# Stores of the down projection from ScalarE's queue, and a new order of rotation, state update and loads

### What is the reference?

```python
# attention: B=4, S=4096, D=2048, H=16 heads, HKV=4, DH=128, chunked
q, k = _rope(x @ wq.T), _rope(x @ wk.T); v = x @ wv.T
scores = einsum('bhid,bhjd->bhij', qi, ki) * diag
o = scores @ vi + (qi * q_dec) @ kv
kv = blk * kv + (ki * k_dec).T @ vi
x = _layernorm(x + o @ wo.T)
# ffn: E=8 experts, F=2048, top 1
expert_idx = argmax(x @ router_w); score = sigmoid(max(x @ router_w))
xs = x * score
h = silu(xs @ gate_w[e]) * (xs @ up_w[e]);  out = h @ down_w[e]     # e: the token's expert
shared = silu(x @ shared_gate_w) * (x @ shared_up_w) @ shared_down_w
x = _layernorm(x + out + shared)
```

### Which lines change?

It has three parts. ScalarE issues the stores of yst itself, six after each six copies, and SyncE no longer carries them; SyncE's load hs_load(0) then stands right behind the h loads. VectorE's step does scores' mask, rotation, state update, where it did mask, update, rotation. And loads are asked for ahead of stores: the residual's first two after the store of tiles 60 and 61, three quarters of hT's first group before the last h stores, the others in a new sequence; the last of the first weights (wkv[3]) comes in two pieces.

```diff
@@ -267,7 +267,7 @@
     s_own = sem("s_own")
     s_rtr = sem("s_rtr")
     s_part = [sem(f"s_part{i}") for i in range(4)]
-    s_wkb = sem("s_wkb")
+    s_wkb = [sem(f"s_wkb{i}") for i in range(2)]
     s_xw = [sem(f"s_xw{i}") for i in range(4)]
     s_xo = [sem(f"s_xo{i}") for i in range(4)]
     s_wq = [sem(f"s_wq{i}") for i in range(8)]
@@ -417,8 +417,8 @@
                 t.wait_ge(s_part[q], 16)
                 t.wait_ge(s_xw[q], 16)
                 for d0 in (0, 2):
-                    if q == 0 and d0 == 2:
-                        t.wait_ge(s_wkb, 16)
+                    if q in (0, 3) and d0 == 2:
+                        t.wait_ge(s_wkb[q // 3], 16)
                     for i in range(4):
                         b0 = i % 2 + 4 * (i // 2)
                         for d in (d0, d0 + 1):
@@ -968,7 +968,9 @@
                     v.wait_ge(pe_o, n - 1)
                 v.tensor_tensor(sT[n % 2][:, :], pb[n % 2][:, :], dgm[g % 2][:, :],
                                 ALU.mult).then_inc(dv_m, 1)
-                if n % 16 != 15:
+            if 1 <= s <= 64:
+                rope(s - 1)
+            if n >= 0 and n % 16 != 15:
                     v.wait_ge(pe_d, nupd(n) + 1)
                     v.wait_ge(ac_kv, n + 1)
                     if nupd(n) > 0:
@@ -980,8 +982,6 @@
                                                    pb[7][:, hh * 128:(hh + 1) * 128],
                                                    ALU.mult, ALU.add)
                     m.then_inc(dv_u, 1)
-            if 1 <= s <= 64:
-                rope(s - 1)
 
 
         def ln_small(i, r, base):
@@ -1425,13 +1425,20 @@
         for c in range(3):
             a.wait_ge(s_hst[c], 16 * 31)
         for j in range(8):
-            for m in range(12):
-                n = 512 if m < 11 else 256
-                sm_, cnt = pair_done(16 + j, m)
-                a.wait_ge(sm_, cnt)
-                if j >= 1:
-                    a.wait_ge(s_ys[m // 6], 96 * j)
-                a.copy(yst[m][:, 0:n], pb[m % 6][:, 0:n]).then_inc(ac_y, 1)
+            for p in range(2):
+                for m in range(6 * p, 6 * p + 6):
+                    n = 512 if m < 11 else 256
+                    sm_, cnt = pair_done(16 + j, m)
+                    a.wait_ge(sm_, cnt)
+                    if j >= 1:
+                        a.wait_ge(s_ys[p], 96 * j)
+                    a.copy(yst[m][:, 0:n], pb[m % 6][:, 0:n]).then_inc(ac_y, 1)
+                for m in range(6 * p, 6 * p + 6):
+                    n = 2 if m < 11 else 1
+                    a.wait_ge(ac_y, 12 * j + m + 1)
+                    a.dma_start(bass.AP(y_s, 2 * m * 128 * 2048 + j * 256,
+                                        [[2048, 128], [128 * 2048, n], [1, 256]]),
+                                ap(yst[m], 512, 0, [[256, n], [1, 256]])).then_inc(s_ys[p], 16)
 
         for i in range(16):
             r = i % 2
@@ -1459,10 +1466,13 @@
 
         g.dma_start(wkv[0][:, 0:2048], wkv_d.ap()[0, :, 0:2048]).then_inc(s_part[0], 16)
         g.dma_start(xw[0][:, :], xw_d.ap()[0, :, :]).then_inc(s_xw[0], 16)
-        g.dma_start(wkv[0][:, 2048:4096], wkv_d.ap()[0, :, 2048:4096]).then_inc(s_wkb, 16)
+        g.dma_start(wkv[0][:, 2048:4096], wkv_d.ap()[0, :, 2048:4096]).then_inc(s_wkb[0], 16)
         for i in range(1, 4):
             g.dma_start(xw[i][:, :], xw_d.ap()[i, :, :]).then_inc(s_xw[i], 16)
-            g.dma_start(wkv[i][:, :], wkv_d.ap()[i, :, :]).then_inc(s_part[i], 16)
+            if i < 3:
+                g.dma_start(wkv[i][:, :], wkv_d.ap()[i, :, :]).then_inc(s_part[i], 16)
+        g.dma_start(wkv[3][:, 0:2048], wkv_d.ap()[3, :, 0:2048]).then_inc(s_part[3], 16)
+        g.dma_start(wkv[3][:, 2048:4096], wkv_d.ap()[3, :, 2048:4096]).then_inc(s_wkb[1], 16)
         for i in range(4, 16):
             if i < 7:
                 g.wait_ge(pe_kx, i - 3)
@@ -1719,6 +1729,14 @@
                 y.wait_ge(pe_q, 48)
             y.dma_start(o_t[i % 4][:, :], o_s.ap()[i, :, :]).then_inc(s_back[i % 4], 16)
 
+        def xr_load(i):
+            if i >= 2:
+                y.wait_ge(dv_pr, 4 * (i - 1))
+            else:
+                y.wait_ge(dv_q, 64)
+            y.dma_start(xres[i % 2][:, :], xt_d.ap()[i * 128:(i + 1) * 128, :]
+                        ).then_inc(s_xr[i % 2], 16)
+
         for n in range(64):
             g, tt = n // 16, n % 16
             y.wait_ge(ac_o, n + 1)
@@ -1730,17 +1748,9 @@
                 gt_load(n // 16 + 2)
             if 52 <= n < 56:
                 o_load(n - 52)
-
-        def xr_load(i):
-            if i >= 2:
-                y.wait_ge(dv_pr, 4 * (i - 1))
-            else:
-                y.wait_ge(dv_q, 64)
-            y.dma_start(xres[i % 2][:, :], xt_d.ap()[i * 128:(i + 1) * 128, :]
-                        ).then_inc(s_xr[i % 2], 16)
-
-        xr_load(0)
-        xr_load(1)
+            if n in (60, 61):
+                xr_load(n - 60)
+
         for i in range(16):
             y.wait_ge(ac_x1, i + 1)
             y.dma_start(x1_s.ap()[i * 128:(i + 1) * 128, :], x1b[i % 2][:, :]
@@ -1778,6 +1788,7 @@
             if q == 0:
                 if w4 == 0:
                     y.wait_ge(pe_w, 11 * 15 + 6)
+                    y.wait_ge(s_hst[0], 16 * 30)
                 elif w4 == 1:
                     y.wait_ge(pe_ch, 256)
                 elif w4 == 2:
@@ -1788,7 +1799,10 @@
                     y.wait_ge(dv_s, 16 + NU)
                     y.wait_ge(s_hss[0], 16 * 6)
                     y.wait_ge(s_hss[1], 16 * 6)
-                y.wait_ge(s_hst[w4 % 3], 16 * 31)
+                if w4 >= 1:
+                    y.wait_ge(s_hst[w4 % 3], 16 * 31)
+            if q == 3 and w4 == 0:
+                y.wait_ge(s_hst[0], 16 * 31)
             n = 512 if w4 < 5 else 384
             nf = 4 if w4 < 3 or q < 3 else 3
             run = [[1, nf * 512]] if n == 512 else [[512, nf], [1, n]]
@@ -1805,6 +1819,9 @@
             for n in between(j):
                 if n % 4 == 3 and n < 40:
                     hs_store(n // 4)
+            if j == 15:
+                for q in range(3):
+                    h_load(0, q)
             for g4 in range(3):
                 he_store(NG * j + g4)
             for g in hq_groups(j, 1):
@@ -1812,37 +1829,34 @@
             for n in after(j):
                 if n % 4 == 3 and n < 40:
                     hs_store(n // 4)
-        for w4 in range(2):
-            for q in range(4):
-                h_load(w4, q)
+        h_load(1, 0)
+        h_load(1, 1)
+        h_load(0, 3)
+        h_load(1, 2)
+        h_load(1, 3)
         for q in range(4):
             h_load(2, q)
         hs_store(10)
-        for q in range(4):
-            for w4 in range(3, 5):
-                h_load(w4, q)
-            if q == 0:
-                hs_store(11)
-        for q in range(4):
-            h_load(5, q)
+        h_load(3, 0)
+        h_load(4, 0)
+        hs_store(11)
+        h_load(3, 1)
+        h_load(4, 1)
+        h_load(5, 0)
+        for q in (2, 3):
+            h_load(3, q)
+            h_load(4, q)
+            h_load(5, q - 1)
+        h_load(5, 3)
 
         def hs_load(b):
             if b >= 2:
                 y.wait_ge(pe_fd, 16 * (b - 1))
             y.dma_start(hsb[b % 2][:, :], hs_s.ap()[b, :, :]).then_inc(s_hsl[b % 2], 16)
 
-        for pp in range(12 * 8):
-            j, m = pp // 12, pp % 12
-            n = 2 if m < 11 else 1
-            if pp == 90:
-
-                y.wait_ge(pe_w, 11 * 23 + 6)
-                hs_load(0)
-            y.wait_ge(ac_y, pp + 1)
-            y.dma_start(bass.AP(y_s, 2 * m * 128 * 2048 + j * 256,
-                                [[2048, 128], [128 * 2048, n], [1, 256]]),
-                        ap(yst[m], 512, 0, [[256, n], [1, 256]])).then_inc(s_ys[m // 6], 16)
-
+        y.wait_ge(pe_w, 11 * 23 + 6)
+        hs_load(0)
+        y.wait_ge(pe_ch, 384)
         for b in range(1, 4):
             hs_load(b)
```

### What did one profiled run look like?

One profiled execution on the slowest core, in us unless ns is written; L12 is line 12 of the kernel. 1 busy time (PEld: TensorE's weight loads), 2 busy tenths in 40 slices (PEclk: granted clock), 3 DMA queues, 4 the chain that ended last, 5 costly groups with the idle time before them and its releaser, 6 DMA issues.

```text
span 2611.0 us, 46837 instructions; the slowest of 8 cores (2588.0 to 2611.0 us)
## 1 busy us (share of the span) xinstructions
PE 2462.8 (94%) x16766; PEld 1567.2 (60%) x16766; DVE 728.9 (28%) x1622; ACT 589.5 (23%) x1107; POOL 504.2 (19%) x758
## 2 busy tenths in 40 slices
PE   6999999988999999999999999999997989977997
PEld 2444444434454467777777777777775868853443
DVE  1642677753443311111111111111110000002764
ACT  0010455542444121122121111111120111100211
POOL 1010455540000231111111111111110112210221
PEclk9999999998999999999999999999998999988998
DMA  8999787795776769999999999999889999995752
GB/s 150 156 151 114 127 134 134 114 190 166 186 191 149 165 146 176 172 175 177 174 174 181 176 171 163 166 174 171 149 234 263 226 213 227 227 179 151 243 180 109
DMA packets 161639, 452.06 MB, mean 173 GB/s; under 512 B 25232, under 2 KB 79504, under 8 KB 154000
## 3 DMA queue, kind: packets, MB, share of 16 engines
q0 software_dynamic: 81120, 346.10, 74.2%
q1 hardware_dynamic: 80304, 102.96, 13.1%
HBM read 645.47 MB, written 105.55 MB: 288 GB/s over the span
## 4 chain that ended last, share of the span: by engine, by line
PE 78%; DMA 11%; SPq 5%; DVE 3%; ACT 2%; issue 1%; POOL 0%; DVEq 0%; ACTq 0%; POOLq 0%
PE pb L779 27%; PE pb L751 12%; PE pb L570 8%; PE pb L875 7%; PE pb L527 6%; SPq L1842 5%; PE pb L637 4%; DMA y_s<-yst 4%; PE pb L454 4%; PE pb L456 4%; DMA ch<-eg 3%; DMA wkv<-wkv 2%; PE pb L862 1%; DMA hT<-he_s 1%; DMA sgw<-su 1%
## 5 line engine op out<-in xcount | busy, mean ns | idle before, releaser
L779 PE MATMUL pb<-ch,xsT 128*128 x5888 | 666.9, 273 | 4.1 <-DVE xsT L1175 1.9
L779 PEld LDWEIGHTS pb<-ch,xsT 128*128 x5888 | 570.9, 98 | 76.6 <-issue 5.8
L779 PE MATMUL pb<-ch,hT 128*128 x2944 | 337.0, 276 | 47.1 <-ACT yst L1434 30.8
L779 PEld LDWEIGHTS pb<-ch,hT 128*128 128x128 bf16 x2944 | 287.0, 99 | 96.8 <-issue 59.9
L751 PE MATMUL pb<-xsT,sgw 128*128 128x512 bf16 x1536 | 336.5, 379 | 3.4 <-DMA sgw<-su 1.6
L1204 DVE SCALAR_TENSOR_TENSOR hb<-pb,scS,sge 128x128 bf16<-128x128 f32 x368 | 99.0, 344 | 609.6 <-ACT sge L1381 609.1
L751 PEld LDWEIGHTS pb<-xsT,sgw 128*128 128x128 bf16 x1536 | 149.2, 98 | 181.5 <-issue 7.2
L570 PE MATMUL pb<-wo,o_t 128*128 128x512 bf16 x992 | 224.3, 382 | 13.9 <-DVE pre L1014 13.9
L527 PE MATMUL pb<-xT,wq 128*128 128x512 bf16 x1024 | 230.9, 379 | 0.9 <-DVE t L949 0.3
L1569 POOL DMA_DIRECT2D ch<-eg x256 | 136.6, 538 | 457.3 <-PE pb L779 400.5
L875 PE MATMUL pb<-dw,hsb 128*128 128x512 bf16 x896 | 193.5, 379 | 0.0
(11 more groups left out here) (181 smaller groups left out, 2213.5 us busy)
## 6 DMA issues: line engine op xcount, KB each, us to landing
ch<-eg POOLq DMA_DIRECT2D x256, 512.0 KB, 29.7
pc_s<-ed POOLq DMA_DIRECT2D x72, 512.0 KB, 7.7
ch<-pc_s POOLq DMA_DIRECT2D x72, 512.0 KB, 16.7
ch<-ed POOLq DMA_DIRECT2D x56, 512.0 KB, 19.0
xres<-xt SPq DMA_DIRECT2D x16, 1024.0 KB, 8.6
y_s<-yst SPq DMA_DIRECT2D x88, 128.0 KB, 19.4
he_s<-hst SPq DMA_DIRECT2D x78, 128.0 KB, 10.4
hT<-he_s SPq DMA_DIRECT2D x18, 512.0 KB, 19.1
```

What stands on the lines that cost most here:

```text
L779: m = t.matmul(pb[i // 2][:, o:o + 256], lhs(w, k), cols(w, c), start=k == 0 and i % 2 == 0, stop=k == 15, skip_group_check=True)
```

### What were the times without the change?

| | |
|---|---|
| time, median of 3 | 2621.8 us (2617.79 to 2676.14) |
| the profiled execution's own time | 2612.51 us |
| its span on the slowest core (7) | 2611.0 us; the others 2588.0 to 2610.9 |
| TensorE busy | 2462.8 us (94%) |
| VectorE, ScalarE, GpSimd busy | 28%, 23%, 19% |
| y_s stores, issue to landing, median | 19.4 us (88 of 128 KB) |
| hT loads, issue to landing, median | 19.1 us (18 of 512 KB) |

### What did the forecast say?

TensorE works for 94% of the span, so only its waits and the low clock after them can be won back. Terms 13 + 8 + 7 + 1 + 5 + 3 = 37 us from about 2620; predicted 2586 us, 2560 to 2612.

### What happened to the run time?

Change in run time: -1.0%.

The kernel after took 2590.38 us (median of 6, lowest 2580.91) against 2618.02 us before (median of 6): the ratio is 0.9897, 95% interval 0.9866 to 0.9927. The profiled execution took 2587.52 us with a span of 2586.0 us on core 7, so it can be read against core 7 of before. For the experiments the kernel before was run eight times more (median 2615.05 us), and their ratios go by those runs.

The account below looks back on a forecast made before the run.

Parts of the forecast that it names:

- the main cause: Attention stage: with rotation ahead of the state update, 13 of the 15.5 us TensorE waits for rotated q are won.
- the down stage's term: Down stage: eviction waits stay or grow by 10 us, the hs wait nearly vanishes; net gain 5 us.
- the load of hs: Down stage: hs leaves some 20 us earlier, its 15.4 us wait nearly vanishes; the last six evictions take part of that place.
- The residual's load: Wait for the residual (13.9 us): its load goes out two tiles earlier; about 8 us won.
- hT's loads: Wait for hT (14.5 us): three of the twelve first loads leave some 14 us earlier; about 7 us won.
- The first weights: TensorE's wait for the first weights: 1 us won.
- The clock: Low clock after TensorE's waits, over the whole kernel: some 3 us won.
- the wait for evicted banks: Down stage: ScalarE stands in the stores' hold, evictions behind it; the 30.8 us stay and may grow by 10.
- The strongest way to the other side: Down stage: six 5 us stores block ScalarE 30 us per 20 us half; 2690 us. Slower by over 2%: 0.04.

### Why was the prediction right, and which steps missed?

The forecast was 2586 us; the kernel took 2590.38 us, 27.6 less than before in the medians, a ratio of 0.9897. The forecast's terms add up to 37 us, which from its 2620 us gives 2583, so its figure is 3 us off its own sum. The way and the main cause were right. What failed is the sign of the down stage's term, and the sizes of the others. Two of them were too small and the rest too large: in the mean of the eight cores the span shrank by 22.9 us and not by 37, and the total came out nearer than its parts because the misses went both ways.

Two parts of the change made it faster, and one did not. The mean span over all cores, in the executions behind the ratios, was 2602.3 us before, 2585.6 with VectorE's new order alone, 2572.4 with the new order and the new loads but the stores left on SyncE's queue, and 2578.0 with the whole change. Executions of one kernel differ in this mean by 2 to 14 us. By it the order gave 16.7 us and the loads 13.2, and moving the stores (with the load of hs behind them) took 5.6 back, if anything.

**The main cause: VectorE rotates q before it updates the state.** TensorE had waited 15.5 us in 16 places for the rotated q, because the update ran first though it is wanted later. The forecast gave the new order 13 us. With the order changed alone the kernel took 2600.91 us, ratio 0.9948, half of the whole gain; attention and output projection together took 15.4 us less in the mean of the eight cores, of 20.4 with all of the change. With the whole change the wait was 1.8 us on core 7, and the later update cost 0.6 us. This step held, with a rider: TensorE, which now reached the end of the attention stage sooner, met a new wait there, for ScalarE's copy of the state. No core had it before, and with the order alone every core did, 2.4 to 8.6 us; on core 7, where it was 8.0, ScalarE had stood 10.33 us in a wait for a store of the attention results. In the mean it was 5.6 us, as much as the wait for the residual lost (13.6 to 8.6). An engine that gets ahead runs into the next buffer still being stored.

**The residual's load, two tiles earlier: forecast 8 us.** Attention and output projection took 6.4 us less when the loads were moved in addition to the order and the stores stayed on SyncE's queue (544.7 to 538.3 us), 5.0 less with the whole change (539.7). In the mean of the eight cores the wait for the residual fell from 13.6 to 5.2 us, but with the order alone it had already fallen to 8.6. The term was too large, because another part of the change had taken some of the same wait.

**hT's loads, three of them 14 us earlier: forecast 7 us.** The gap before the down stage went from 14.1 to 10.2 us. The mechanism held, with half the size: on core 7 the three loads left 21 us ahead of the others (1902.04 and 1923.13 us), but the load that TensorE waits for still took 23.08 us there, against 27.84 before.

**The first weights in two pieces: forecast 1 us.** The first q projection started 3.6 us earlier (266.0 to 262.4). Before, TensorE had waited three times for weights there, 9.0 us in all on core 7, the last time before 48.70 us; now it waits once, 5.7 us. The clock gave nothing here. After a wait the matmuls started 0.43 us apart for a while, the 1.2 GHz level, where they otherwise start 0.22 us apart, and this stretch only came at another time: the granted clock was 0.83 from 24 to 34 us and 0.88 from 44 to 58 before, 0.70 and 1.00 after, and from 14 to 58 us 0.92 in both. The term missed by a factor of three, in the right direction.

**The clock: forecast 3 us over all.** TensorE's busy time, for the same matmuls, fell from 2457.7 to 2455.4 us in the mean of the eight cores. This term was about right.

**The down stage: forecast 5 us won, measured 4.2 us lost.** Two things were said. First, that ScalarE would stand in the hold of the stores and that the wait for evicted banks might grow by 10 us: it grew from 29.7 to 37.0 us in the mean of the eight cores. With the copies given to VectorE, so that they no longer stood behind the issues, the stage was 8.4 us shorter (407.4 against 415.8). Second, that the load of hs, the shared expert's activations, would leave early and its wait of 15.4 us nearly vanish, less a part for the last six evictions: this is the step that failed. A net of 5 us is about 15.4 less 10, so that part was put at nothing. The wait for hs went, and the wait for the last evictions took most of its place, 10.4 us where 14.2 had been in the mean, and 16.0 where 15.4 had been on core 7. TensorE needs both before the first shared product, and on core 7 the last six copies began at 2341.49 us, when a store issued 42.20 us before had landed. So 7.3 us more and 3.8 us less of waits give the 3.5 us by which the stage's waits grew. What the early load of hs is worth by itself no run shows, since none changed it alone. All of these are differences of one profiled execution each, in which the stage varies by some 10 us between cores, and by 29 with the copies on VectorE.

The strongest way to the other side was that at 5 us a store six stores would block ScalarE for 30 us in most of the 16 halves, and the kernel would end at 2690 us. It did not come, because 5 us is the hold at the end of the stage and not its mean: the 96 stores of core 7 were issued in 2.4 us each before and in 2.6 us after, half of them in under 0.9 us.

As a whole, moving the stores to ScalarE's queue gained nothing: with them, and the load of hs, left as they were on SyncE's the kernel took 2581.65 us, ratio 0.9876 (0.9859 to 0.9894), where the whole change had 0.9897 (0.9866 to 0.9927). Whether it is truly faster than with the move is not settled, since the intervals overlap; that the move isn't what made the kernel faster is. The Trainium skill, page "Trainium Kernel Development and Optimization", section "Key Constraints", says that transfers issued from SyncE, ScalarE and GpSimd all run on the same 16 DMA engines and interleave, so that issuing from several only saves issue time. The trace agrees: the median store took 20.9 us to land from ScalarE's queue and 19.4 from SyncE's.

**Why the stage can give so little.** Its DMA engines are busy all the time: from 1990 to 2345 us their share was 1.01 to 1.03 on the slowest core of every variant. With the same bytes in half as many pieces (and rows in the wrong places, so that only its time counts), TensorE's waits for evictions fell from 47.4 to 1.4 us in the mean of the eight cores, yet waits of 13.2 us for the expert weights and 20.6 us for the shared ones came up, and the stage kept only 11.6 us of it (404.2 us). The rate was 219 GB/s against 221. That the bytes limit the stage fits this, and is not shown, as no run moved fewer. The Trainium skill, page "DMA: Bandwidth & Descriptors", section "Queues, rings and completion order", says that a DMA engine takes turns between the queues that have work, one packet at a time. This fits what was measured, and no run shows the turns themselves: with fewer pieces the stores landed sooner (14.7 us for 20.9) and the weights later (30.4 for 18.4). What the stores gained in this stage, the weights paid for the most part.

### What carries over to other kernels?

Within one engine's step, put first what another engine waits for next, even if it became ready second: here two statements changed places and gave half the gain, for 0.6 us of waits for the later one. Then look for the buffer that the faster engine runs into next: here it was 5.6 us of waits behind a store. Before a transfer is moved to another engine's queue, ask whether the queue or the DMA engines hold it: if the latter, the hold moves along (here 245 us of issues over 96 stores, where there had been 233), and it should not be given to an engine that has evictions to make. When the DMA engines are full over a stage, a wait that is taken away can come back at whatever is loaded last (here 46.0 us of waits went and 11.6 us were won); look at the stage's length, not at the wait.

### What did the hardware show that was not expected?

The issue of a 128 KB store in 256 pieces took from 0.37 to 17.27 us on core 7, and ScalarE made no copy in the 40.34 us in which it issued five of them; in 128 pieces of twice the size the longest issue was 1.35 us, on core 1. Full DMA engines do not make an issue long by themselves: the one at 1996.3 us took 0.37 us, with their busy share at 1.01 in the 6.3 us before it. What else it takes is open. The pieces did not change the rate of the engines (221 and 219 GB/s over 370 us), only how long each transfer took to land. And in the mean of eight cores a stage may gain 8 us with no clear change in the kernel's time (2591.38 us against 2590.38), since the slowest core decides: with the copies on VectorE the spans went from 2547.2 to 2591.3 us, with the stores on SyncE from 2564.3 to 2581.5.
